# Products of a constant tile in the waits of a two-layer decoder

## The edit

A helper issues n products of the constant tile by itself into the first 128 columns of a bank that is not in use, and 21 calls of it stand at waits: in a0 (24, 9, 4, 5, and 5 in each of four steps), x0 (14, 12, 26, 8), f0 (30, 5), a1 (14, 5, 8, 8), x1 (5, 6) and f1 (22, 5, 8, 5). That is 243 products on a core. The tile becomes fp32r and is made by a VectorE memset at the start, on which TensorE waits once; its transfer, its rounded copy and the wait for that are gone. Ahead of the last probabilities of x0 TensorE now also waits for the squares of the last queries.

```diff
+def spin(k, bank, n):
+    for _ in range(n):
+        k.nc.tensor.matmul(bank[:, 0:P], k.uniform[:], k.uniform[:], start=True, stop=True)
...
     def tensor(pe, context_keys):             # a0
+        spin(k, XB, 24)
         pe.wait_ge(m.kv_lo, 1)
...
+        spin(k, XB, 9)
         query(0)
+        spin(k, TB[0], 4)
         pe.wait_ge(m.kv_done, 1)
...
         stack(0, 0)
+        spin(k, TB[0], 5)
         pe.wait_ge(m.cst_split, 2)
...
         for u in range(UB + 6):
+            if u < 4:
+                spin(k, TB[1], 5)
             if u + 1 < UB:
                 scores(u + 1)
...
         context(pe, 1, range(KT))             # x0
+        spin(k, TB, 14)
         norm.transpose(pe, 0)
+        spin(k, TB, 12)
         norm.transpose(pe, 1)
...
+        pe.wait_ge(m.q_sq, NT * X0_GROUPS)
+        spin(k, QB[0], 26)
         probabilities(pe, X0_GROUPS - 1)
+        spin(k, QB[0], 8)
         project(pe, X0_GROUPS - 1)
...
+        if thresholded:                       # f0, f1 (thresholded: f1)
+            spin(k, HB, 22)
         norm.transpose(pe, 0)
+        if thresholded:
+            spin(k, HB, 5)
         w.wait(pe, weights)
...
+        spin(k, YB[0], 8 if thresholded else 30)
         for t in range(tiles):
             pe.wait_ge(m.hw_done, t + 1)
             last = nc.tensor.transpose(HB[:, t * P:(t + 1) * P], hw[:, t], k.ident[:])
         last.then_inc(m.ht_ready, 1)
+        spin(k, YB[0], 5)
         pe.wait_ge(m.ht_lo, 1)
...
-    mean_w = sb("mean_w", [P, P], R)          # a1
...
-        act.wait_ge(k.cst_in, k.CST)
-        nc.scalar.activation(mean_w[:], k.uniform[:], ACT.Copy).then_inc(m.cst_split, 1)
...
+        spin(k, VB[0], 14)
         norm.transpose(pe, 0)
+        spin(k, VB[0], 5)
         w.wait(pe, "a1_v")
...
-        pe.wait_ge(m.cst_split, 1)
...
-            last = nc.tensor.matmul(MB[:], mean_w[:], v, start=i == 0, stop=i == len(passes) - 1)
+            last = nc.tensor.matmul(MB[:], k.uniform[:], v, start=i == 0, stop=i == len(passes) - 1)
...
+        spin(k, QB, 8)
         transpose(STEPS - 1)
         attend(STEPS - 2)
+        spin(k, QB, 8)
         for p in range(STEPS - 3, STEPS - 1):
...
+        spin(k, XB, 5)                        # x1
         norm.transpose(pe, 0)
+        spin(k, XB, 6)
         w.wait(pe, "x1_v")
...
-                     (k.uniform[:], a["uniform"]), (k.own_tile[:], a["own_tile"]))
+                     (k.own_tile[:], a["own_tile"]))
...
             def _(dve):
+                nc.vector.memset(f32(k.uniform[:]), 1 / S).then_inc(m.uniform, 1)
                 a0.vector(dve)
...
             def _(pe):
+                pe.wait_ge(m.uniform, 1)
                 a0.tensor(pe, x0.context_keys)
```

More of the change, by code:

```diff
@@ L1258, in l1_self_attention @@
     KB, VB, MB, MTB = (k.ps[0], k.ps[3], k.ps[4], k.ps[5]), k.ps[6:8], k.ps[1], k.ps[7]
-    m = semaphores(k, "a1", "cst_split k_ready k_hi k_lo v_ready v_hi v_lo mean_ready mean_out mean_t mean_hi mean_lo "
+    m = semaphores(k, "a1", "k_ready k_hi k_lo v_ready v_hi v_lo mean_ready mean_out mean_t mean_hi mean_lo "
                    "q_ready q_hi q_lo s_ready masked max_done exp_done inv_done p_done t_ready t_hi t_lo o_ready o_hi o_lo "
@@ L1860, in build @@
         k.norms, k.mask = sb("norms", [P, 2]), sb("mask", [P, NT, CTX])
-        k.anticausal, k.uniform = sb("anticausal", [P, P]), sb("uniform", [P, P])
+        k.anticausal, k.uniform = sb("anticausal", [P, P]), sb("uniform", [P, P], R)
         k.own_tile = sb("own_tile", [P, 2])
         k.ps = [ctx.enter_context(nc.psum_tensor(f"bank{i}", [P, 512], F)) for i in range(8)]
-        m = semaphores(k, "all", "cst_in half ctx_high ctx_low cleared stored")
+        m = semaphores(k, "all", "cst_in uniform half ctx_high ctx_low cleared stored")
         k.cst_in = m.cst_in
@@ L2060, in layouts @@
     a["anticausal"] = (np.tril(np.ones((P, P))) * MASKED).astype(np.float32)
-    a["uniform"] = np.full((P, P), 1 / S, np.float32)
     a["before"] = np.repeat(np.tril(np.ones((NE, NE), np.float32), -1)[None], P, 0)
```

## The program it belongs to

```python
def reference(x, ctx, mask, ...):                # x (4, 256, 512), ctx (4, 64, 512), fp32
    x = layernorm(x + L0_attn(x))                # 32 heads of 16, one key/value head, causal
    x = layernorm(x + L0_xattn(x, ctx, mask))    # 32 heads of 128, 8 key/value heads, RMS norms of q and k
    x = layernorm(x + L0_ffn(x))                 # dense 512x512 + 8 experts of rank 16, top 2
    x = layernorm(x + L1_attn(x))                # 32 heads of 128, 4 key/value heads
    #   scores = where(triu(ones, k=1) == 0, -1e9, scores): only later keys count;
    #   the last row has none, and so it takes the mean of all values (1/256 each)
    x = layernorm(x + L1_xattn(x, ctx))          # keys and values of [ctx; x], 4 key/value heads
    x = layernorm(x + L1_ffn(x))                 # dense + 8 experts of rank 16, thresholded gate
    return x
```

## Baseline

| | |
|---|---|
| Time, median of 3 runs | 539.81 us (538.27 to 541.63) |
| Profiled execution, its own time | 540.63 us |
| Span of the slowest core (core 3); others | 538.8 us; 534.3 to 537.3 us |
| Mean granted TensorE clock, by core | 0.937 (core 3) to 0.957 |
| Busy: PE, PEld, DVE, ACT, POOL | 474.8, 395.9, 278.4, 290.0, 315.8 us |
| Chain that ended last, by engine | PE 69%, DVE 11%, ACT 7%, POOL 6%, issue 4%, DMA 2% |
| Longest waits of PE | a_kv products 6.7 us, for the split input; L1207 5.6 us, for the routed rows (DVE); first query 4.8 us, for w_low; L239 of the last norm 4.3 us, for the normed rows; L782 3.1 us, for x_pb (POOL) |

### Profiler output for the unedited kernel

The page is one execution under the profiler, slowest core; times in us unless marked ns, Lnnn a source line. Parts: engine busy times, 40 slices in busy tenths (PEclk is TensorE's granted clock), DMA queues, the critical chain, the costliest instruction groups (busy, mean ns, idle before and its releaser), DMA issues.

```text
span 538.8 us, 8486 instructions; the slowest of 8 cores (534.3 to 538.8 us)
## 1 busy us (share of the span) xinstructions
PE 474.8 (88%) x2982; PEld 395.9 (73%) x2982; DVE 278.4 (52%) x609; ACT 290.0 (54%) x793; POOL 315.8 (59%) x281
## 2 busy tenths in 40 slices
PE   2779996999999996749998999999878999999964
PEld 2657663767777764538997989998666999999843
DVE  1278726265555554672456655556545354444524
ACT  2588723465555561323585677775812476566630
POOL 1088945355555584632196968778831095765961
PEclk9599997999999987958998999999999999999976
DMA  7994114744444446000029234242440246441000
GB/s 196 334 223 141 33 69 126 265 158 161 154 156 154 162 150 234 0 0 1 2 74 317 92 145 149 86 158 85 150 156 1 76 160 235 157 165 71 2 0 19
DMA packets 12825, 67.60 MB, mean 125 GB/s; under 512 B 2672, under 2 KB 3184, under 8 KB 5232
## 3 DMA queue, kind: packets, MB, share of 16 engines
q1 hardware_dynamic: 12784, 67.06, 37.2%
HBM read 66.80 MB, written 0.26 MB: 124 GB/s over the span
## 4 chain that ended last, share of the span: by engine, by line
PE 69%; DVE 11%; ACT 7%; POOL 6%; issue 4%; DMA 2%; SPq 1%; POOLq 0%; ACTq 0%; DVEq 0%
PE bank L54 44%; PE bank L1739 5%; POOL w_low L164 4%; PE bank L805 2%; PE bank L797 2%; ACT w_high L150 2%; PE bank L1761 2%; DMA w_raw<-in_a_wq 2%; DVE a_ol L1417 1%; PE bank L239 1%; PE bank L833 1%; PE bank L625 1%; PE bank L258 1%; PE bank L264 1%; PE bank L610 1%
## 5 line engine op out<-in xcount | busy, mean ns | idle before, releaser
L164 POOL TENSOR_TENSOR w_low<-w_raw,w_high 128x512 fp32r<-128x512 f32 x159 | 203.5, 1302 | 51.4 <-ACT w_high L150 51.4
L150 ACT ACTIVATE w_high<-w_raw 128x512 fp32r<-128x512 f32 x152 | 87.1, 632 | 5.8 <-DMA w_raw<-in_a_wq 5.8
L54 PE MATMUL bank<-xT_high,w_high 128*128 128x256 f32 (+1 forms) x176 | 51.5, 293 | 4.9 <-DVE w_low L167 4.8
L1289 POOL TENSOR_TENSOR a_pb<-a_pb,a_rinv 128x512 f32<-128x512 f32 (+1 forms) x32 | 25.8, 828 | 43.9 <-DVE a_rinv L1404 43.8
L54 PE MATMUL bank<-xT_low,w_high 128*128 128x256 f32 (+1 forms) x176 | 50.8, 289 | 0.0
L54 PE MATMUL bank<-xT_high,w_low 128*128 128x256 f32 (+1 forms) x176 | 50.7, 288 | 0.0
L1593 POOL TENSOR_TENSOR x_pb<-x_pb,x_rinv 128x640 f32<-128x640 f32 x16 | 20.0, 1253 | 37.5 <-DVE x_rinv L1702 37.5
L1342 ACT ACTIVATE a_pb<-bank,a_nmax 128x256 f32<-128x256 f32 x64 | 26.4, 418 | 25.8 <-DVE a_nmax L1396 24.6
L54 PEld LDWEIGHTS bank<-xT_high,w_high 128*128 128x128 f32 x176 | 34.2, 194 | 6.0 <-DVE w_low L167 5.1
L54 PE MATMUL bank<-w_high,a_oh 128*128 128x512 f32 x72 | 30.5, 424 | 6.7 <-DVE a_ol L1418 5.9
L54 PEld LDWEIGHTS bank<-xT_low,w_high 128*128 128x128 f32 x176 | 34.3, 195 | 0.1
(11 more groups left out here) (280 smaller groups left out, 1359.3 us busy)
## 6 DMA issues: line engine op xcount, KB each, us to landing
w_raw<-in_x_wq SPq DMA_DIRECT2D x16, 1024.0 KB, 5.9
w_raw<-in_x_wo SPq DMA_DIRECT2D x16, 1024.0 KB, 5.5
w_raw<-in_a_wo SPq DMA_DIRECT2D x9, 1024.0 KB, 5.9
w_raw<-in_a_wq SPq DMA_DIRECT2D x8, 1024.0 KB, 6.1
w_raw<-in_x_wk SPq DMA_DIRECT2D x3, 1024.0 KB, 18.6
w_raw<-in_x_wv SPq DMA_DIRECT2D x3, 1024.0 KB, 5.2
w_raw<-in_f_w SPq DMA_DIRECT2D x2, 1024.0 KB, 5.3
w_raw<-in_a_wk SPq DMA_DIRECT2D x1, 1024.0 KB, 5.2
```

The costliest lines, as they stand in the source:

```text
L54: last = nc.tensor.matmul(out, lhsT, rhs, start=start and i == 0, stop=stop and i == len(passes) - 1, skip_group_check=cover)
L150: self.nc.scalar.activation(self.high[:, slot, c], raw, ACT.Copy).then_inc(self.m.high_act, 1)
L164: self.nc.gpsimd.tensor_tensor(self.low[:, slot, c], raw, f32(self.high[:, slot, c]), ALU.subtract).then_inc(self.m.low_pool, 1)
L1289: last = nc.gpsimd.tensor_tensor(pv, pv, rinv[:, p % 2, :, q:q + 1].to_broadcast([P, 2, S - q * P]), ALU.mult)
```

## Forecast, written ahead of the run

The prediction took TensorE to bound the kernel almost everywhere except at stage boundaries. It counted 2 us in the first attention and about 10 us elsewhere, 12 us in all, from 539.8 to about 528 us, range 521 to 535 us.

## On the chip

The kernel now needs 1.1% less time.

The changed kernel takes 534.12 us (median of 4 runs, 532.94 to 534.66); its ratio to the kernel before on the same chip is 0.989 (95% interval 0.9846 to 0.9933), so about 5.9 us less (3.6 to 8.3). The forecast was 528 us, 12 us less.

What follows compares the result with a forecast made beforehand.

Steps and rivals of the forecast that it cites:

- TensorE isn't the bound at the boundaries, and the clock is low after them: At stage boundaries TensorE waits for small operations on other engines; after such waits the granted clock is 0.50, 1.2 GHz.
- The first attention gives 2 us: In a0, 2 of 4.6 us kept: the clock still falls before the first query, and fillers overrun waits of 0.7 us.
- The other boundaries give 10 us of at most 13: At the boundaries after the first attention, about 10 of 13 us come back, allowing for waits filled in part.
- the fillers fit into the wait: At the waits, 243 fillers last 27 us if the clock holds, against 64 us of idle time of the array.
- The forecast took half: In the reached stretches, half of the array's busy time at 0.50 can come back, 17.6 us at most.
- its 35.3 us: Busy time of the array at 0.50 in six stretches that the change reaches, all on the path that sets the end.
- Overruns add 0.5 us at ten places: At some ten places the clock falls anyway, fillers take 0.22 us and overrun, giving 545 us; chance of slower 0.04.
- The constant made on the chip is worth nothing: Making the constant on the chip removes one small transfer and one rounding, neither on the path.

## Afterwards

### Why the prediction was half right

The direction and the mechanism held, and the size was off by half: 12 us were forecast, 528 us, and 5.9 us (0.989, 0.9846 to 0.9933) measured, 534.1 us. That this lies inside the stated range of 521 to 535 us is due to its width.

**The main cause.** The gain is the array's own products that run at 2.4 GHz instead of 1.2 GHz after a stage boundary. In the profiled executions the time at a granted clock of 0.50 fell from 55.4 to 22.3 us on the mean of the cores, the part of it in which the array works on its own products from 36.1 to 15.8 us, and the mean span by 8.2 us, from 536.6 to 528.4. With the fillers left out and everything else of the change kept, the kernel takes what it took before (ratio 0.9999, 0.9985 to 1.0012). With fillers lengthened to the end of most waits, 8.2 us at the low level are left and the ratio is 0.9793 (0.9776 to 0.981), 529.0 us. The Trainium skill, "TensorE: Matmul & The Clock Gate", section "What's actually happening", says the same of the direction, that the throttled state is the default and activity releases it. The traces agree: 24 fillers, the first work of the array in the changed kernel, start 0.216 us apart, and later fillers 0.11 us.

**TensorE isn't the bound at the boundaries, and the clock is low after them.** Right: the 0.50 rows with a fully busy array stand there, save one stretch in a1's loop, and those at the boundaries are what moved.

**The first attention gives 2 us.** Right: its last attention product starts 2.4 us earlier; with its fillers left out it starts at 78.6 us, as before (78.4). That the clock would still be low in the first query was right too: its products start 0.21 us apart with the fillers on seven of eight cores. The second query, which also ran at that rate, now runs at 0.11 us.

**The other boundaries give 10 us of at most 13.** This is the step that failed. They gave 5.8 us on the mean of the cores (8.2 less 2.4). Two factors of the term were too large.

The first is how much of the low-level time comes back. The forecast took "the fillers fit into the wait" for enough and kept 10 of 13. Of 27.9 us of own products at the low level behind the first attention (a1's loop not counted), 16.4 us came back. A wait that is filled in part can still lose the clock: behind 30 fillers 2.3 us stayed idle ahead of f0's routed rows, behind 22 fillers 1.83 to 1.89 us ahead of f1's transposes, and the clock fell behind the first on all eight cores and behind the second on seven. f1's 512-column products still started 0.43 us apart; with 39 fillers in place of 22, 0.24 us.

The second is what a microsecond of them is worth. The forecast took half. The 16.4 us gave 5.8 us, and with the longer fillers 27.4 us (2.1 of them in a1's loop) gave 9.6 us: 0.35 both times. Part of the reason shows in the records: on core 4, f1's four norm transposes took 1.11 us at the low level and take 0.66 us at the full one, 0.41 of their time less and not half. The rest isn't shown. By 0.35 all of the 27.9 us would be worth some 10 us, an estimate from these two kernels.

The forecast had its 35.3 us from core 3 alone. That did little harm: this core's own products at the low level took 45.0 us by all its clock rows, of which the table of stretches has 38.3, and the mean core's 36.1.

**A fall was moved, not removed.** At the end of x0 the array used to drop to the low level at 203 to 208 us and was back by 215, before f0's products. With fillers there and none at f0's entry, the drop came later on two cores, at 210 to 214 us, onto f0's first products. From f0's first transposes to its routed rows it takes 16.4 or 16.5 us on every core before, 18.0 us on the two cores of the changed kernel with that drop and 16.5 on the others; with the lengthened fillers it is 18.1 us on the five cores that have it and 16.5 on the three that don't.

**The metric is the slowest core.** Whether the clock falls in a half-filled wait differs by core: x0's first query took 4.62 us on core 4 and 2.81 us on core 7 of one execution. But this doesn't explain the shortfall: over 14 executions of the kernel before and 4 of the changed one the mean span fell by 6.5 us (535.5 to 529.0), as much as the time did within its interval, and the distance from the fastest to the slowest core didn't grow (7.3 and 7.0 us). The same section of the Trainium skill says that the point at which the clock changes varies from run to run; that cores of one launch differ as well is what these traces add.

**Overruns add 0.5 us at ten places (the way to a slower kernel).** They don't: 16 fillers in a1's last steps and five ahead of x1's first transposes held these transposes back by 1.0 us, and the stretch to f1's transposes took 258.4 us with them and 258.0 without. With these 21 left out the ratio is 0.9912 (0.9883 to 0.994), no different.

**The constant made on the chip is worth nothing.** Right, by the run without fillers: ratio 0.9999.

### What to carry to other kernels

Size fillers for the clock from the idle time that remains behind them in the trace of the kernel with fillers, on every core, and then look at where the next low stretch went. Filling a wait in part brings part of the gain: from f0's routed rows to a1's first scores it took 29.9 us without fillers, 27.2 us with 2.3 us left idle ahead of them and 26.5 us with none. It can also push the fall onto the next products. Don't count half of the low-level time as gain: here own products at the low level were worth 0.35 us per us. And compare several executions before reading anything from the spread of the cores in one.

### What else the runs showed of the hardware

A filler of 128 columns of type fp32r isn't cheaper than a product of 256: at the start of the changed kernel 24 of them take 5.38 us, 0.216 us from start to start, and the 256-column products behind them start 0.21 us apart; at the full level it is 0.11 us for fillers and 0.12 us for most of the 256-column products.

The clock rows can't be trusted early in a launch. Timeline of the changed kernel, core 4:

```profile
1.06 5.38 PE L72 MATMUL bank<-uniform 128*128 128x128 f32 x24 [1.06 <-DVE uniform L1993]
...
13.79 0.42 PE L54 MATMUL bank<-xT_low,w_high 128*128 128x256 f32 x1
14.01 0.42 PE L54 MATMUL bank<-xT_high,w_low 128*128 128x256 f32 x1
...
22.57 0.28 PE L54 MATMUL bank<-xT_high,w_low 128*128 128x256 f32 x1
22.68 0.28 PE L54 MATMUL bank<-xT_high,w_high 128*128 128x256 f32 x1
```

and the window of core 4 at the same time:

```profile
13.00:14.00 1.00, 0.59 (x2) 0.59 (x3) 0.81 (x2) 0.09 (x1) 0.00 (x0) 1.00 1.07 434
```

The granted clock reads 1.00, but equal products start 0.22 us apart, as at 0.50, against 0.11 us later. On core 0 of the kernel before they still start 0.21 us apart at 23.8 us, and its first row at 0.50 comes at 88 us. The Trainium skill, "TensorE: Matmul & The Clock Gate", section "Seeing it yourself", warns that the trace's clock events have been seen to be unreliable, and here they are; the distance of starts decides. So the first attention spends more time at the low level than the table gives.

How much of a wait may stay idle before the clock falls stays open. Ahead of f0's first transposes 1.76 us stayed idle on four cores of the changed kernel, and the clock didn't fall; with the longer fillers the same 1.76 us stayed idle on all eight, and it fell on five. No run varied one gap alone.
